# A graph network's softmaxes with the maximum as an activation's bias and the sums accumulated by the exponentials

### What is the reference?

```python
for l in range(3):                                   # L0
    scores = leaky(si[:, :, None] + sj[:, None, :] + attn_b[l], 0.2)
    scores = jnp.where(mask, scores, -jnp.inf)
    attn = jax.nn.softmax(scores, axis=-1)
    h = layernorm(x + attn @ x, g1[l], beta1[l])
    x = layernorm(h + gelu(h @ W1[l] + b1[l]) @ W2[l] + b2[l], g2[l], beta2[l])
x = _layernorm(x_in + x)
Wh = x @ W                                           # L1
e = jnp.where(adj > 0, leaky(s_i[:, :, None] + s_j[:, None, :]), -9e15)
attention = jax.nn.softmax(e, axis=1)
out = _layernorm(x + leaky(attention @ Wh))
```

### Which lines change?

For each softmax the maximum is written negated. The subtraction on VectorE is dropped: four exponentials, one for each tile of 64 columns, take the negated maximum as their bias, and each writes the sum of its results by accum_out. The VectorE sum is dropped too. The waits go with the steps.

```diff
@@ gat_exp (ScalarE)
-                    act.wait_ge(S["gshifted"], upto_gat(j.gat_soft))
+                    act.wait_ge(S["gmax_done"], upto_gat(j.gat_soft))
                     if group_of(j.gat_soft) >= 1:
                         act.wait_ge(S["gprobs"], upto_gat(j.gat_soft) - 1)
-                    act.activation(gex[:, :, :], gss[:, :, :], ACT.Exp).then_inc(S["gexp_done"], 1)
+                    for t in range(T):
+                        a = act.activation(gex[:, t], gss[:, t], ACT.Exp, bias=gmx[:, t:t + 1],
+                                           accum_out=grs[:, t:t + 1])
+                    a.then_inc(S["gexp_done"], 1)
@@ exps (ScalarE)
-                    act.wait_ge(S["shifted"], upto(j.score))
+                    act.wait_ge(S["max_done"], upto(j.score))
                     if j.score >= 1:
                         act.wait_ge(S["probs_done"], upto(j.score - 1))
-                    act.activation(ex[:, :, :], ss[:, :, :], ACT.Exp).then_inc(S["exp_done"], 1)
+                    for t in range(T):
+                        a = act.activation(ex[:, t], ss[:, t], ACT.Exp, bias=mx[:, t:t + 1],
+                                           accum_out=rs[:, t:t + 1])
+                    a.then_inc(S["exp_done"], 1)
@@ gat_sums (VectorE)
-                    dve.tensor_reduce(grs[:], gex[:, :, :], AX.X, ALU.add).then_inc(S["gsums_done"], 1)
-                    wait_alone(S["gsums_done"], upto_gat(n))
@@ gat_shift (VectorE)
-                    dve.tensor_reduce(gmx[:], gss[:, :, :], AX.X, ALU.max).then_inc(S["gmax_done"], 1)
-                    wait_alone(S["gmax_done"], upto_gat(n))
-                    dve.tensor_tensor(gss[:, :, :], gss[:, :, :], gmx[:].rearrange("p (t o) -> p t o", o=1).broadcast_to(
-                        [P, T, nodes]), ALU.subtract).then_inc(S["gshifted"], 1)
+                    dve.tensor_reduce(gmx[:], gss[:, :, :], AX.X, ALU.max, negate=True).then_inc(S["gmax_done"], 1)
@@ softmax_shift (VectorE)
-                    dve.tensor_reduce(mx[:], ss[:, :, :], AX.X, ALU.max).then_inc(S["max_done"], 1)
-                    wait_alone(S["max_done"], upto(j.score))
-                    dve.tensor_tensor(ss[:, :, :], ss[:, :, :], mx[:].rearrange("p (t o) -> p t o", o=1).broadcast_to(
-                        [P, T, nodes]), ALU.subtract).then_inc(S["shifted"], 1)
+                    dve.tensor_reduce(mx[:], ss[:, :, :], AX.X, ALU.max, negate=True).then_inc(S["max_done"], 1)
@@ softmax_sums (VectorE)
-                    dve.tensor_reduce(rs[:], ex[:, :, :], AX.X, ALU.add).then_inc(S["sums_done"], 1)
-                    wait_alone(S["sums_done"], upto(n))
```

More of the change, by code:

```diff
@@ L221, in graph_net_kernel @@
             split_hi split_lo mask_edges mask_ready
-            scores_in sj_ready pairs_done pairs_summed pairs_leaky max_done shifted exp_done sums_done sum_inverse
+            scores_in sj_ready pairs_done pairs_summed pairs_leaky max_done  exp_done  sum_inverse
             probs_done probs_turned
@@ L226, in graph_net_kernel @@
             wa_col_ready wa_turned wa_ready u_added gscores_in gsj_ready m01_ready gpairs_done gpairs_summed gleaky
-            gmax_done gshifted gexp_done gsums_done gsum_inverse  gprobs
+            gmax_done  gexp_done  gsum_inverse  gprobs
             au_done ut_ready gmix_done gmix_leaky out_added out_half""".split()
```

### What did one profiled run look like?

The page is one execution under the profiler, slowest core; times in us unless marked ns, Lnnn a source line. Parts: engine busy times, 40 slices in busy tenths (PEclk is TensorE's granted clock), DMA queues, the critical chain, the costliest instruction groups (busy, mean ns, idle before and its releaser), DMA issues. The chain is left out here.

```text
span 1399.5 us, 26354 instructions
## 1 busy us (share of the span) xinstructions
PE 1341.9 (96%) x9173; PEld 1163.4 (83%) x9173; DVE 1102.3 (79%) x3453; ACT 1042.6 (75%) x1703; POOL 667.1 (48%) x566
## 2 busy tenths in 40 slices
PE   2999999999999999999999999999999999999965
PEld 1888888888888888888888888888888888888854
DVE  6888777787796886878878696887979788696785
ACT  3788787787687787867788687787767787787744
POOL 2443434445454354455545454365555436455541
PEclk9999999999999999999999999999999999999988
DMA  8210000021001000111210001011210000002011
GB/s 274 80 46 9 9 16 27 9 84 46 24 13 31 9 27 16 46 43 42 61 31 28 9 12 32 8 46 49 70 50 12 24 16 28 8 13 69 1 39 65
DMA packets 61873, 53.22 MB, mean 38 GB/s; under 512 B 19720, under 2 KB 59948, under 8 KB 61740
## 3 DMA queue, kind: packets, MB, share of 16 engines
q1 hardware_dynamic: 61740, 51.54, 12.8%
HBM read 30.56 MB, written 8.39 MB: 28 GB/s over the span
## 5 line engine op out<-in xcount | busy, mean ns | idle before, releaser
L623 ACT ACTIVATE gh<-hid,cols 128x512 fp32r<-128x512 f32 x384 | 265.6, 692 | 265.2 <-PE hid L896 261.9
L904 PE MATMUL ff<-w2h,gh 128*128 128x256 f32 x1536 | 443.3, 289 | 6.4 <-DVE gl L1302 6.3
L908 PE MATMUL ff<-w2h,gl 128*128 128x256 f32 x1536 | 434.7, 283 | 0.0
L906 PE MATMUL ff<-w2l,gh 128*128 128x256 f32 x1536 | 432.9, 282 | 0.0
L894 PE MATMUL hid<-hth,w1h 128*128 128x512 f32 x768 | 316.5, 412 | 4.9 <-DVE htl L1529 4.0
L904 PEld LDWEIGHTS ff<-w2h,gh 128*128 128x128 f32 x1536 | 290.2, 189 | 26.4 <-DVE gl L1302 16.5
L896 PE MATMUL hid<-hth,w1l 128*128 128x512 f32 x768 | 303.4, 395 | 0.0
L895 PE MATMUL hid<-htl,w1h 128*128 128x512 f32 x768 | 303.1, 395 | 0.0
L906 PEld LDWEIGHTS ff<-w2l,gh 128*128 128x128 f32 x1536 | 290.5, 189 | 6.4
L908 PEld LDWEIGHTS ff<-w2h,gl 128*128 128x128 f32 x1536 | 289.8, 189 | 0.0
L1302 DVE TENSOR_TENSOR gl<-hid,gh 128x512 fp32r<-128x512 f32 x336 | 228.1, 685 | 73.0 <-ACT hid L624 71.6
(11 more groups left out here) (117 smaller groups left out, 2211.9 us busy)
## 6 DMA issues: line engine op xcount, KB each, us to landing
xs<-xb SPq DMA_DIRECT2D x96, 128.0 KB, 2.4
u<-in_x_dram SPq DMA_DIRECT2D x16, 512.0 KB, 4.9
xb<-in_x_dram SPq DMA_DIRECT2D x15, 512.0 KB, 3.8
out_dram<-u SPq DMA_DIRECT2D x12, 512.0 KB, 3.2
u<-in_L_gnn_W_dram SPq DMA_DIRECT2D x3, 1024.0 KB, 7.3
wh<-in_L_gnn_W_dram SPq DMA_DIRECT2D x3, 1024.0 KB, 7.3
adj_a<-in_adj_dram SPq DMA_DIRECT2D x16, 128.0 KB, 4.1
adj_t<-in_adj_dram SPq DMA_DIRECT2D x16, 128.0 KB, 2.2
```

Of the source, the lines that this page charges most:

```text
L623: act.activation(gh[:, m % 4], hid[:, m % 2], ACT.Gelu, bias=cols[:, c:c + 1])
L904: pe.matmul(ff[:, t], gh[:, m % 4, n], w2h[:, l, m], start=(m == 0 and t % 2 == 0), stop=False, skip_group_check=True)
L906: pe.matmul(ff[:, t], gh[:, m % 4, n], w2l[:, l, m], start=False, stop=False, skip_group_check=True)
L908: a = pe.matmul(ff[:, t], gl[:, m % 4, n], w2h[:, l, m], start=False, stop=(m == M - 1), skip_group_check=True)
```

### What were the times without the change?

| what | before |
|---|---|
| median of 3 runs | 1398.96 us (1396.89 to 1400.22) |
| profiled execution, its own time | 1401.27 us |
| span of the profile | 1399.5 us |
| PE busy | 1341.9 us (96%) |
| DVE busy | 1102.3 us (79%) |
| ACT busy | 1042.6 us (75%) |
| POOL busy | 667.1 us (48%) |
| DVE sums of the exponentials (L1503, L1374) | 48 of 408 ns, 16 of 410 ns |
| ACT exponentials (L738, L692) | 48 of 414 ns, 16 of 418 ns |
| idle of PE until DVE's gl, 60 to 1330 us | 4.8 us in 3 waits |
| PE busy in the last 70 us | 43.2 us |

### Faster or slower?

Change in run time: +1.9%.

The changed kernel takes 1425.74 us in the median of 4 runs (1424.11 to 1427.12) against 1399.58 us before (the median of 4 runs, one more than in the table above): a ratio of 1.0186, 95% interval 1.0168 to 1.0203, so about 26 us slower.

A forecast was written before the change was run, and what follows sets the result against it. The prediction took TensorE to bound the long middle; 12 us of new stall in the 12 two-softmax slots less 5 us of VectorE relief gave +7 us, 1406 us, between 1393 and 1419 us.

The forecast's parts named there:

- The mechanism: In the long middle TensorE sets the pace; ScalarE work added ahead of the next Gelu delays gl and the hidden-layer product.
- The price of one softmax on ScalarE: Four exponentials of 64 columns with bias and sum take 0.8 to 1.4 us, 0.5 to 1.1 more per softmax.
- The stall per slot: In the 12 slots with two softmaxes, 0.6 to 1.9 us of new TensorE stall each, taken as 1 us, so 12 us.
- In most slots this fits in ScalarE's idle time: Outside the 12 slots with two softmaxes, ScalarE's idle time absorbs the added 0.5 to 1.1 us per softmax.
- VectorE's relief of 5 us: Subtraction and sum dropped from VectorE in 64 softmaxes give back 3 us in the middle, 2 in head and tail.

### Why the forecast had the right sign and a quarter of the size

The forecast was 7 us slower, 1406 us and at most 1419; the kernel took 1425.74 us, 26 us slower. In short: the longer run of exponentials on ScalarE delays the first Gelu of the next job, and TensorE waits for what follows from it in 21 slots, 22.4 us in all. The step that failed is the stall that the forecast gave these slots: 1 us in each of 12 and nothing in the rest, where 1.65 us in the 12 and 0.7 us in 9 others were measured.

- **The mechanism: right.** It said that TensorE sets the pace, and that longer exponentials on ScalarE delay the first Gelu of the next job, VectorE's gl tile behind it, and the product that needs the freed bank (gl is the low part of a block of the hidden layer). The main cause of the measured slowdown is this. With ScalarE's four exponentials alone, and VectorE as before, the kernel took 1432.36 us against 1400.4, with 21 waits of TensorE for that tile, 22.1 us in all. The whole change has the same 21 waits with 22.4 us; in the kernel before no matmul waits for it. TensorE's idle time from 105 us to where the tail begins rose from 6.0 to 27.3 us.

- **The price of one softmax on ScalarE: right as a range.** The forecast said 0.5 to 1.1 us more. Measured were about 1.0, near its top: in a slot with both softmaxes the eight exponentials with their reads took 2.79 us where two had taken 0.74, so 2.05 us for two. With the sums put back on VectorE they took 2.04 us. So about 0.65 us per softmax come from the split into four with a bias (which of the two is not shown), and about 0.37 from the four accumulator reads.

- **The stall per slot: the term that was mis-sized first.** The forecast had 0.6 to 1.9 us from one slot's slack of 0.35 us (the time by which the tile was ready before the product that needs it), then took 1 us on the ground that other such slots would have more slack. Hardly any does: in the trace before it is 0.35 us in nine of the 12, 0.54 and 0.67 in two, and 0.06 in one. Stepping the traces against each other, nearly all 12 slots lose 1.6 to 1.7 us (one loses 1.0): 19.2 us in all, not 12. The one slot that had been read (tile ready at 765.16, product at 765.51) was typical, and 2.05 - 0.35 = 1.7 was the sum it asked for.

- **"In most slots this fits in ScalarE's idle time": wrong.** In 9 of the 12 slots just ahead of one with both softmaxes, where a single softmax stands behind a normalisation of the L1 branch, 1.0 us more is also beyond the slack, which was 0.44 us there (tile ready at 738.86, product at 739.30 in the trace before). TensorE loses 0.7 us in each, 6 us in all. In two others of these 12 it gains 2.6 us: 1.5 are a clock drop that the trace before has and the one after has not, and 1.0 are two waits for VectorE that its lighter load cuts from 1.94 to 1.4 us. With the change in L0 alone these 9 stalls are there and the kernel takes 1414.28 us; with it in L1 alone they are absent and it takes 1410.86 us. The other slots, those with no L1 normalisation or second softmax ahead of the exponentials, show no shift: in one of them the tile stood ready 1.95 us early before (794.66 to 796.61) and still 1.02 us early after.

- **VectorE's relief of 5 us: right in size, not in its parts.** With VectorE's two steps dropped and ScalarE as before, the kernel took 1394.42 us against 1400.4, 6 us faster. The 26 us are what ScalarE's added work costs alone, about 32 us, less this relief. The two 6 us are not made of the same parts, though. With VectorE's steps dropped alone, nearly 3 us of it come in the 12 slots, where ScalarE's xb comes 0.2 us sooner. Set beside the kernel with ScalarE's work alone, the whole change gains next to nothing there (19.2 against 19.5 us lost). Its trace is 6.6 us shorter by 0.9 in the head, 2.9 in the tail, 1.1 in the two shortened waits and 1.5 for a clock drop that the other trace happens to have. That the medians add up so neatly is partly luck.

The sum in the terms of the forecast, by the traces' spans (1422.2 - 1399.5 = 22.7 us): 19.2 in the 12 slots, 3.7 in the slots ahead of them with what is gained there, 1.0 in the head, and 1.2 less in the tail. The medians stand 26 us apart and the spans 22.7; the rest lies in the spread between single executions, since the profiled run of before (1401.27 us) took longer than each of its four timed runs and that after was the shortest of its own (1424.11 us).

The Trainium skill, "ScalarE: Activation LUTs", section "What ACT_TABLE_LOAD costs", gives an activation with a bias from a tile as about 280 ns plus 0.833 ns a column, and an overlap of about 93 ns between neighbours. An estimate from these figures is 333 ns for 64 columns, with starts 240 ns apart. This case's traces agree: 336 ns in the mean, and 0.24 us between starts where no accumulator is read.

### What carries over to other kernels?

Before cutting one instruction into several on an engine, price each piece with its fixed cost: here 64 columns with a bias took 336 ns where 256 columns without one took 414. An engine that is idle a quarter of the time can still be what the bottleneck waits for, at the one place where its result is due; the question is the slack there, not its busy share, and when one slot of a regular pipeline shows 0.35 us of it, take that number for all such slots unless a row says otherwise, and read the neighbouring kinds of slot too. Moving work from a 79% busy engine to a 75% busy one was a loss, because the place where the second received it had 0.35 us of slack ahead of the engine that sets the pace.

### What did the runs show of the hardware that was not expected?

- Each accumulated sum on ScalarE is a second instruction, ACTIVATION_READ_ACCUMULATOR, 187 ns long, which moved the start of the next exponential from 0.24 to 0.33 us. So four exponentials of 64 columns with sums take as long from start to start, each, as one exponential of all 256 columns did before (761.16 to 761.49 us).

- Waits of the same length can differ in what TensorE's clock does after them. The kernel before has two waits of TensorE for VectorE's gl of nearly the same length:

```profile
649.03 0.39 PE L904 MATMUL ff<-w2h,gh 128*128 128x256 f32 x1 [1.94 <-DVE gl L1302]
...
985.77 0.39 PE L904 MATMUL ff<-w2h,gh 128*128 128x256 f32 x1 [1.93 <-DVE gl L1302]
```

  After the first the granted clock was at half, 1.2 GHz, for 3.4 us; after the second it stayed at 2.4 GHz. The two stretches, with the granted clock in the column PEclk:

```profile
core 0: us, PE busy (x) PEld busy (x) DVE busy (x) ACT busy (x) POOL busy (x), PEclk, DMA share, GB/s
640.00:660.00 20.00, 18.07 (x117) 15.53 (x116) 17.62 (x64) 13.21 (x21) 7.82 (x7) 0.91 0.24 73
980.00:1000.00 20.00, 18.07 (x124) 15.32 (x123) 19.19 (x70) 14.12 (x23) 10.21 (x8) 1.00 0.18 55
```

  The kernel with L1's softmax changed alone has waits of 1.94 us at both places and no drop:

```profile
645.00:665.00 20.00, 18.06 (x126) 15.45 (x126) 19.05 (x67) 14.25 (x23) 8.91 (x9) 1.00 0.24 73
```

  The kernel with ScalarE's work alone has waits of 1.98 us at both, kept its clock after the first and lost it after the second (0.91 from 1000 to 1020 us). Set against the kernel before, each of these two gains 1.5 us at the slot near 650 us, which is what the drop cost. The kernels that changed VectorE's part of the L0 softmax gain 2.0 us there: their wait is 1.4 us, 0.5 shorter, and none of their traces has a drop at either place. Why one wait of 1.94 us was followed by a drop and another was not stays open.
